# Delta rule: TensorE unrolled over the chunks of two stages, expansions by ScalarE and VectorE, transfers back and norms moved

**Profiler page.** One profiled execution on the slowest core, in us unless ns is written; L12 is line 12 of the kernel. 1 busy time (PEld: TensorE's weight loads), 2 busy tenths in 40 slices (PEclk: granted clock), 3 DMA queues, 4 the chain that ended last, 5 costly groups with the idle time before them and its releaser, 6 DMA issues. The chain is left out here.

```text
span 1637.5 us, 51189 instructions
## 1 busy us (share of the span) xinstructions
PE 1246.5 (76%) x17173; PEld 894.4 (55%) x17174; DVE 861.3 (53%) x3038; ACT 567.4 (35%) x1479; POOL 618.7 (38%) x684
## 2 busy tenths in 40 slices
PE   5760644888444829999999997088899999489994
PEld 2450534776332307777777775056576666256663
DVE  3450584746889004454545453653666664456664
ACT  3510211433431103333333332233454554433333
POOL 0030011463137744666666666154011112153443
PEclk9855555998755969999999999589899999799997
DMA  2049430000013759999999765500000000200001
GB/s 82 0 113 72 22 116 3 0 7 0 17 41 128 246 198 284 248 232 230 238 236 230 124 109 75 180 1 1 2 2 2 2 2 2 77 1 0 0 0 52
DMA packets 120955, 138.18 MB, mean 84 GB/s; under 512 B 43680, under 2 KB 105504, under 8 KB 120608
## 3 DMA queue, kind: packets, MB, share of 16 engines
q1 hardware_dynamic: 67920, 78.22, 18.9%
q0 software_dynamic: 27648, 34.21, 12.6%
q10 hardware_dynamic: 25296, 24.58, 5.2%
HBM read 140.61 MB, written 56.12 MB: 120 GB/s over the span
## 5 line engine op out<-in xcount | busy, mean ns | idle before, releaser
L1334 POOL DMA_INDIRECT sum_dram<-ex_y,ex_idx x160 | 249.0, 1556 | 161.9 <-DVE ex_y L1453 105.9
L1394 PE MATMUL ex_p_gv<-ex_w,ex_xt 128*128 x640 | 217.3, 462 | 0.0
L1405 PE MATMUL ex_p_y<-ex_w,ex_ht 128*128 x640 | 164.1, 379 | 0.0
L1448 DVE TENSOR_TENSOR ex_h<-ex_sg,ex_p_gv 128x176 f32<-128x176 f32 x160 | 54.1, 338 | 182.5 <-ACT ex_sg L1427 182.5
L1405 PEld LDWEIGHTS ex_p_y<-ex_w,ex_ht 128*128 128x128 f32 x640 | 121.5, 190 | 41.6
L1394 PEld LDWEIGHTS ex_p_gv<-ex_w,ex_xt 128*128 128x128 f32 x640 | 109.7, 192 | 34.4 <-issue 0.9
L1773 ACT ACTIVATE at_pt<-at_p_r 128x1024 f32<-128x1024 f32 (+3 forms) x128 | 89.9, 703 | 99.9 <-PE at_p_r L1850 93.7
L1726 POOL TENSOR_SCALAR_AFFINE_SELECT at_pt<-at_pt 128x512 f32<-128x512 f32 x64 | 40.6, 634 | 215.8 <-ACT at_pt L1773 215.8
L1164 POOL DMA_INDIRECT xs_dram<-ro_rows,ro_posu x96 | 93.4, 973 | 48.8 <-issue 27.4
L1850 PE MATMUL at_p_r<-at_q,ad_kt 32*128 32x128 f32 x1280 | 107.1, 295 | 0.4 <-ACT at_pt L1773 0.2
L1432 ACT ACTIVATE ex_ht<-ex_p_h 128x256 f32<-128x256 f32 x160 | 61.3, 383 | 126.1 <-PE ex_p_h L1371 126.1
(11 more groups left out here) (265 smaller groups left out, 2688.0 us busy)
## 6 DMA issues: line engine op xcount, KB each, us to landing
ex_w<-in_w_x SPq DMA_DIRECT2D x160, 608.0 KB
ex_xs<-xs_dram ACTq DMA_DIRECT2D x160, 134.5 KB, 3.8
xs_dram<-zeros SPq DMA_DIRECT2D x65, 134.5 KB, 3.1
sum_dram<-zeros SPq DMA_DIRECT2D x8, 538.0 KB, 4.5
kvb_dram<-kvb SPq DMA_DIRECT2D x4, 1024.0 KB
mkv<-kvb_dram SPq DMA_DIRECT2D x64, 64.0 KB, 6.9
cb_more<-sum_dram SPq DMA_DIRECT2D x8, 512.0 KB
sum_dram<-ex_y,ex_idx POOLq DMA_INDIRECT x160, 4.6
```

Source lines behind the costliest of these rows:

```text
L1334: pool.indirect_dma_start(sum_dram[k % NS], bass.IndirectOffsetOnAxis(idx[k % YB][:, 0:1], 0), y[k % YB][:, :], None, compute_op=ALU.add). ...
L1394: last = pe.matmul(p_gv[k % 2][:, 0:2 * FE], xt[:, k % 2, c, :], w_[:, ds(w, 1), c * 2 * FE:(c + 1) * 2 * FE].rearrange("p o f -> p (o f)" ...
L1405: last = pe.matmul(p_y[k % 2][:, 0:D], ht[:, k % 2, c, :], w_[:, ds(w, 1), own].rearrange("p o f -> p (o f)"), start=c == 0, stop=c == KF - 1)
```

**Old kernel.**

| | us |
|---|---|
| median of 3 executions (1638.36 to 1641.8) | 1639.15 |
| the profiled execution | 1639.28 |
| its span | 1637.5 |
| TensorE busy in the span | 1246.5 |
| VectorE busy | 861.3 |
| ScalarE busy | 567.4 |
| GpSimd busy | 618.7 |

**Reference program.**

```python
def _delta_rule(q, k, v, beta):
    # q,k,v: [B,H,L,Dh]; beta: [B,H,L]
    def step(S, inp):
        qt, kt, vt, bt = inp
        v_pred = jnp.einsum('bhk,bhkv->bhv', kt, S)
        delta = (vt - v_pred) * bt[..., None]
        S = S + kt[..., None] * delta[:, :, None, :]
        ot = jnp.einsum('bhk,bhkv->bhv', qt, S)
        return (S, ot)
...
q, k, v = hidden_states @ Wq, hidden_states @ Wk, silu(hidden_states @ Wv)
q, k = (l2n(q), l2n(k))                     # per head of 16
q = q * dh ** (-0.5)
beta = sigmoid(hidden_states @ Wb)
o = _delta_rule(q, k, v, beta)
o = o * rsqrt(mean(o * o, axis=-1, keepdims=True) + EPS)    # per head
o = o * o_norm_weight
return o.reshape(b, l, d) @ Wo
```

**Change tried.**

- Layout's 64 transfers back from HBM go elsewhere: 32 to SyncE's queue in the scores stage, 16 to SyncE's and 16 to ScalarE's in the invert stage. The W stage's TensorE waits for all.
- The products of beta with the identity are made by GpSimd in the project stage, in space of `mkv` that is not yet used, and TensorE's sums of them stand in one run at the start of layout.
- In scores and W, TensorE's program has the 32 chunks written out, reads `kqt` and `mkv` in place, and the copies into `ds_kq` and `dw_mk` are gone. The keys' expansion goes from VectorE to ScalarE, W's first expansion from GpSimd to VectorE, and its second is shared by ScalarE and VectorE.
- Out takes mean squares as 128 tokens x 16 heads instead of spread over all 256 channels, takes root and reciprocal of that, and spreads the result by ScalarE and a product with the identity.

```diff
+        @block.gpsimd
+        def _(pool):
+            def diagonal(n, k):
+                pool.wait_ge(b_out, n + 3)
+                pool.tensor_tensor(spare(n), beta[:, ds(n, 1), :].rearrange("p o h -> p (o h)").unsqueeze(2)
+                                   .to_broadcast([P, H, C]),
+                                   st.c("eye16").unsqueeze(1).to_broadcast([P, H, C]), ALU.mult).then_inc(bx_ok, 1)
+
+            pipeline(pool, NT, 2, (0, diagonal))
...
-            pe.sem_inc(bt_ps, 2)
+            for n in range(NT):
+                b, tb = divmod(n, TB)
+                for hg in range(HG):
+                    last = pe.matmul(p_b[:, b * HG + hg, tb * CT:(tb + 1) * CT], spare(n)[:, hg * HP:(hg + 1) * HP, :],
+                                     st.c("heads"), start=True, stop=True)
+            last.then_inc(bt_ps, 1)
             with pe.Fori(0, TB) as tb:
                 for b in range(B):
                     n, u = tb * B + b, b % 2
-                    pe.wait_ge(bx_ok, n + 1)
-                    for hg in range(HG):
-                        last = pe.matmul(p_b[:, b * HG + hg, ds(tb * CT, CT)], bx[:, u, hg * HP:(hg + 1) * HP, :],
-                                         st.c("heads"), start=True, stop=True)
-                    last.then_inc(bt_ps, 1)
...
-                    pool.wait_ge(bt_ps, n + 1)
-                    pool.tensor_tensor(bx[:, u], beta[:, ds(t, 1), :].rearrange("p o h -> p (o h)").unsqueeze(2)
-                                       .to_broadcast([P, H, C]),
-                                       st.c("eye16").unsqueeze(1).to_broadcast([P, H, C]), ALU.mult).then_inc(bx_ok, 1)
...
-                             ).then_inc(st_d, 16)
-            sp.wait_ge(st_d, 16 * TB)
-            back = kvb_dram.rearrange("(b c j) (g h) w -> h j c b g w", b=B, j=C, g=HG)
-            for h in range(HP):
-                for b in range(B):
-                    for hg in range(HG):
-                        sp.dma_start(mkv[h * C:(h + 1) * C, :, b * HG + hg, C:C + KVW],
-                                     back[h, :, :, b, hg, :]).then_inc(mkv_ld, 16)
+                             ).then_inc(stored, 16)
+
+
+def read_back(eng, kvb_dram, mkv, mkv_ld, heads):
+
+    rows = kvb_dram.rearrange("(b c j) (g h) w -> h j c b g w", b=B, j=C, g=HG)
+    for h in heads:
+        for b in range(B):
+            for hg in range(HG):
+                eng.dma_start(mkv[h * C:(h + 1) * C, :, b * HG + hg, C:C + KVW],
+                              rows[h, :, :, b, hg, :]).then_inc(mkv_ld, 16)
 
 
...
+        @block.sync
+        def _(sp):
+            sp.wait_ge(stored, 16 * TB)
+            read_back(sp, kvb_dram, mkv, mkv_ld, range(HP // 2))
+
         @block.scalar
         def _(act):
-            def copy_kq(n, u):
+            def expand_k(n, u):
                 act.wait_ge(s_ps, n + 1)
-                act.activation(kq[:, u], kqt[:, ds(n, 1), :, :, :].rearrange("p o g s i -> p (o g) s i"),
-                               ACT.Copy).then_inc(kq_ok, 1)
-
-            pipeline(act, NC_, 2, (0, copy_kq))
+                for s in range(2):
+                    act.activation(kbd[:, u, :, s, :], kqt[:, ds(n, 1), :, 0, :].rearrange("p o g d -> p (o g) d"),
+                                   ACT.Identity, scale=st.c("pair")[:, s:s + 1]).then_inc(kbd_ok, 1)
+
+            pipeline(act, NC_, 2, (0, expand_k))
 
         @block.vector
         def _(dve):
-            def expand_k(n, u):
-                dve.wait_ge(s_ps, n + 1)
-                expand(st, dve, kbd[:, u], kqt[:, ds(n, 1), :, 0, :].rearrange("p o g d -> p (o g) d"), kbd_ok)
-
...
             pe.sem_inc(s_ps, 2)
-            pe.sem_inc(m_out, 2)
-
-            def scores(n, u):
-                pe.wait_ge(kbd_ok, n + 1)
-                pe.wait_ge(kq_ok, n + 1)
-                pe.wait_ge(m_out, n + 1)
+
+            for n in range(NC_):
+                u = n % 2
+                pe.wait_ge(kbd_ok, 2 * n + 2)
+                if n > 1:
+                    pe.wait_ge(m_out, n - 1)
                 pe.sem_inc(begun, 1)
                 for g, q in tiles():
-                    last = pe.matmul(p_s[u][q, g, 0:2 * C], kbd[q, u, g, :, :], kq[q, u, g, :, :],
+                    last = pe.matmul(p_s[u][q, g, 0:2 * C], kbd[q, u, g, :, :], kqt[q, n, g, :, :],
                                      start=True, stop=True)
                 last.then_inc(s_ps, 1)
 
-            pipeline(pe, NC_, 2, (0, scores))
...
+            read_back(sp, kvb_dram, mkv, mkv_ld, range(HP // 2, 3 * HP // 4))
...
+            read_back(act, kvb_dram, mkv, mkv_ld, range(3 * HP // 4, HP))
...
-        @block.gpsimd
-        def _(pool):
-            def expand_t(n, u):
-                pool.wait_ge(w_ps, n + 1)
-                expand(st, pool, tbd[:, u], att_c[:, :, :, ds(n, 1)].rearrange("p g j o -> p g (j o)"), tb_ok)
-
-            pipeline(pool, NC_, 2, (0, expand_t))
...
-            act.sem_inc(wk_ok, 2)
-            act.sem_inc(wv_out, 1)
-            act.wait_ge(mkv_ld, 16 * HP * G)
-
-            def copy_mk(n, u):
-                act.wait_ge(x_ps, n + 1)
-                act.activation(mk[:, u], mkv[:, ds(n, 1), :, 0:C + 2 * DH].rearrange("p o g w -> p (o g) w"),
-                               ACT.Copy).then_inc(mk_ok, 1)
+            act.sem_inc(wk_dve, 2)
+            act.sem_inc(wv_out, 2)
 
             def take_w(n, u):
                 act.wait_ge(w_ps, n + 3)
-                act.wait_ge(wk_ok, n + 1)
-                act.activation(wc[:, u % 2], p_w[:, :, 0:DH], ACT.Copy).then_inc(w_out, 1)
+                act.wait_ge(wv_out, n + 1)
+                act.wait_ge(wk_dve, n + 1)
+                act.activation(wc[:, u], p_w[:, :, 0:2 * DH], ACT.Copy).then_inc(w_out, 1)
+
+            def keep_v(n, u):
                 act.activation(mkv[:, ds(n, 1), :, C + DH:C + 2 * DH].rearrange("p o g v -> p (o g) v"),
-                               p_w[:, :, DH:2 * DH], ACT.Copy).then_inc(wv_out, 1)
-
-            pipeline(act, NC_, 4, (0, copy_mk), (1, take_w))
+                               wc[:, u, :, DH:2 * DH], ACT.Copy).then_inc(wv_out, 1)
+
+            def expand_w(n, u):
+                act.wait_ge(w_out, n + 1)
+                act.wait_ge(x_ps, n + 3)
+                act.activation(wkd[:, u, :, 1, :], wc[:, u, :, 0:DH], ACT.Identity,
+                               scale=st.c("pair")[:, 1:2]).then_inc(wk_act, 1)
+
+            pipeline(act, NC_, 2, (0, take_w), (1, keep_v), (0, expand_w))
 
         @block.vector
         def _(dve):
             dve.sem_inc(x_ps, 4)
 
+            def expand_t(n, u):
+                dve.wait_ge(w_ps, n + 1)
+                expand(st, dve, tbd[:, u], att_c[:, :, :, ds(n, 1)].rearrange("p g j o -> p g (j o)"), tb_ok)
+
             def expand_w(n, u):
                 dve.wait_ge(w_out, n + 1)
                 dve.wait_ge(x_ps, n + 3)
-                expand(st, dve, wkd[:, u % 2], wc[:, u % 2], wk_ok)
+                dve.tensor_scalar(wkd[:, u, :, 0, :], wc[:, u, :, 0:DH], st.c("pair")[:, 0:1], None,
+                                  ALU.mult).then_inc(wk_dve, 1)
 
...
             pe.sem_inc(w_ps, 2)
-            pe.sem_inc(i_out, 1)
+            pe.wait_ge(mkv_ld, 16 * HP * G)
 
             def w_part(n, u):
                 pe.wait_ge(tb_ok, n + 1)
-                pe.wait_ge(mk_ok, n + 1)
-                pe.wait_ge(wv_out, n + 1)
+                if n > 0:
+                    pe.wait_ge(w_out, n)
                 pe.sem_inc(begun, 1)
                 for g, q in tiles():
-                    last = pe.matmul(p_w[q, g, 0:2 * DH], tbd[q, u % 2, g, :, :], mk[q, u, g, C:C + 2 * DH],
+                    last = pe.matmul(p_w[q, g, 0:2 * DH], tbd[q, u % 2, g, :, :], mkv[q, n, g, C:C + 2 * DH],
                                      start=True, stop=True)
                 last.then_inc(w_ps, 1)
 
             def x_part(n, u):
-                pe.wait_ge(wk_ok, n + 3)
-                pe.wait_ge(i_out, n + 1)
+                pe.wait_ge(wk_act, n + 1)
+                pe.wait_ge(wk_dve, n + 3)
+                if n > 0:
+                    pe.wait_ge(i_out, n)
                 pe.sem_inc(begun, 1)
                 for g, q in tiles():
-                    last = pe.matmul(p_x[q, g, 0:C + DH], wkd[q, u % 2, g, :, :], mk[q, u, g, 0:C + DH],
+                    last = pe.matmul(p_x[q, g, 0:C + DH], wkd[q, u % 2, g, :, :], mkv[q, n, g, 0:C + DH],
                                      start=True, stop=True)
                 last.then_inc(x_ps, 1)
 
-            pipeline(pe, NC_, 4, (0, w_part), (1, x_part))
+            pipeline(pe, NC_, NC_, (0, w_part), (1, x_part))
...
             def take_root(b, u):
+                act.wait_ge(ms_ps, b + 1)
+                if b > 1:
+                    act.wait_ge(r_ps, HG * (b - 1))
+                    act.wait_ge(wide, HG * (b - 1))
+                act.activation(r[:, u % 2], p_ms[:, :, :], ACT.Sqrt, bias=eps[:, :],
```

(149 more changed lines are left out.)

**After the run.** Slower: a run takes 1.5% more time than it did.

The changed kernel takes 1664.19 us (median of 4 executions, 1663.28 to 1666.92) against 1640.47 us (1638.36 to 1642.5) for the kernel before: a ratio of 1.0148, 95% interval 1.0128 to 1.0167. It is slower by about 24 us, or 1.5%, which is clear of the noise. The profiled execution has a span of 1662.4 us.

The account below looks back on a forecast made before the run. The prediction took TensorE's fetches of new code, 3.8 us per 16 KB packet, to bound the unrolled scores and W; -57 + 49 + 24 + 3 - 4 = +15 us and a few more gave 1656 us, range 1630 to 1682.

Parts of the forecast that it names:

- The transfers back leave the path: Layout's end: the 64 transfers back move beside scores and inversion, landed before W, so about 57 us leave the path.
- W: W stage: unrolled, all 32 chunks are new code at 3.8 us each, 122 us against 73, 49 us more.
- The rival, straight code that is fetched ahead: Scores and W: code fetched while TensorE works, W keeps 73 us, scores 42 or less; about 1575 us; faster had 0.13.
- The scores: Scores stage: 16 packets at 3.8 us, 61 us against 42, 19 us more, plus an estimated 5 us beside the transfers.
- Layout: Layout stage: the loop loses about 5 us of beta products but has them ahead of it, an estimated 3 us more.
- Out: Output stage: drops 26 us of VectorE's reciprocals but gives TensorE more small products, 4 us less.
- The chain at a lower clock: Chain stage: it starts at a lower clock, a few us more on top of the +15 us.
- Cheaper expansions and copies don't matter behind fetches: Unrolled scores and W: expansions and copies become cheaper, which doesn't matter behind instruction fetches; no size given.
- The sum: Whole kernel: -57 + 49 + 24 + 3 - 4 = +15 us, and a few more for the chain's lower clock.

**Why the prediction was right.**

The change was forecast to make the kernel 15 us slower and a few more, at 1656 us; it takes 1664.19 us against 1640.47. The chances didn't go with that: if a difference counts only from 2% on, the measured 1.5% is no difference, to which 0.07 had been given against 0.80 for slower, and by the same mark the forecast of 1656 us, 1.0% above the kernel before, was no difference either.

The main cause of the outcome is TensorE's instruction fetch. Written out for 32 chunks, the scores and W stages bring 40 more packets of 16 KB (92 against 52 in the kernel as a whole), and the two stages take 82.2 us more (scores 41.7 to 71.6, W 73.0 to 125.3): 2.06 us a packet. In W 45.3 us of it are idle time in which TensorE waited for no operand (11.4 to 56.7 us), and 12.5 us are its products at the lower clock (52.7 to 65.3 us busy); waits for data that fell away make up the difference to 52.3. With TensorE's program in both stages a loop of 2 and 4 chunks again, which left out only that each chunk reads its own operands, the kernel took 1573.78 us with 53 packets: 90 us less. With the loops, copies and expansions of the kernel before in these two stages it took 1579.56 us, with the right operands.

- **The transfers back leave the path: right.** They were to give 57 us. With them alone put back into layout, that stage took 59.7 us more, and the kernel 1705.17 us. They were also to be landed before W: the DMA engines were idle from about 228 us on and W began at 233.1. The inversion with its 32 transfers took 42.3 us, and 41.2 to 41.3 in the three other runs that had them there, against 41.4 before, so they cost nothing there that stands out of the scatter.
- **W: right.** Forecast 3.8 us for each of 32 chunks, 122 us; measured 125.3, and 120.6 with the same program for that stage in the run that had only the transfers back put back into layout. The period was read off the kernel before, where the first eight chunks of W were new code too.
- **The rival, straight code that is fetched ahead, so that the kernel takes 1575 us: it fell.** A fetch isn't fully hidden behind the 2.1 to 2.3 us of products in a packet; where no transfers run beside, 1.1 to 2.3 us are left as idle time of TensorE at each, 1.9 on average over W's 30 stops. Whether a part of each fetch is hidden, no run shows. The Trainium skill, page "Runtime: NRT & Kernel Launch", section "Instruction fetch mechanics", says that instructions come in blocks of 16 KiB, 256 of them, and the trace agrees: 0.52 MB in 32 packets for the 8,192 instructions of W. It also says that the next block is fetched while the current one runs, so that a boundary is mostly hidden. The runs don't bear the second half out: W has 56.1 us of idle time at 30 boundaries.
- **The scores: right in mechanism, the term too small.** Forecast were 61 us for the fetches and an estimated 5 us for their meeting the transfers; measured 58.1 us without transfers beside them and 71.6 with them. So the meeting cost 13.5 us (9.3 by the run that changed only W's program into a loop of 14 chunks gone through twice: its scores, with the same program and transfers, took 67.4 us), and that estimate is the step that missed most: it had a fetch every 3.8 us grow by under 1 us, and it grew to 5.0 to 6.5. The 61 us were 2.9 too many, which by chance hid a part of that.
- **Layout: 3 us more was forecast, 1.8 came,** as the run of beta products takes 13.2 us ahead of the transposes and the loop is shorter for it. Load and project, where GpSimd now expands beta, took 3.6 us more, which the forecast had at nothing; it was 2.5 to 3.6 us more in all runs with the change, and its cause wasn't isolated.
- **Out: right.** 4 us less forecast, 3.8 measured. VectorE's eight reciprocals of 3.3 us have become four of 0.54 us, and TensorE has 192 small products in the stage instead of 80. Its waits for data there fell from 15.0 to 6.9 us. That its additional products fill most of the room is argued and not isolated.
- **The chain at a lower clock: missed.** A few us were forecast; it took 65.1 and 65.0 us. The granted clock was 0.50 only in its first 4 us and 0.99 behind them (0.81 and 0.98 before).
- **Cheaper expansions and copies don't matter behind fetches: right as far as the trace shows.** In the written-out scores TensorE waited for an expansion once, at the start (3.0 us), and then only for instructions. Without fetches the two versions differ: as loops, the scores without copies took 36.0 us and with them 41.6. The waits for expansions were as long in both, though; the clock was higher without the copies (0.83 against 0.54).
- **The sum.** The stages moved 24.9 us where the terms of the forecast give 15. W had 3.3 us too little, the scores 5.9, load and project 3.6, the inversion 0.9 and out 0.2; the layout, at -57.9 us for a forecast of -57 and +3, had 3.9 too much, and this error of the other sign brought the total nearer.

Together the transfers, the beta products and the norms, with the two loops of the kernel before, gave 1579.56 us, 60 us under the kernel before. The written-out programs, with the copies gone, took that back and 25 us more.

**What to carry to other kernels.**

TensorE's instructions have a price of their own when they are new: about 2 us for each 256 on top of 2 us of small products, as measured in this kernel. Before a loop over 32 x 32 products is written out, count its instructions and look in the kernel at hand at the first passage through a loop and the later ones; if the first has stops in the middle of batches and packets on the instruction queue, straight code will be like it to the end. The copies to fixed places that such a loop needs are the smaller price: the scores took 36.0 us as a loop without them, 41.6 with them, and 71.6 written out.

Transfers that only a barrier waits for, such as the 64 here that kept SyncE for 54.9 us at the end of a stage, can be moved beside work that is a resident loop, one whose instructions have been fetched and stay: the scores as a loop took 41.6 us with the DMA engines 90% busy beside them and 41.7 us without. Beside written-out code the same transfers cost 13.5 us.

**What the runs showed of the hardware.**

- Code that has run isn't kept for good: a body of 4 packets of 16 KB ran its later passes without a stop for a fetch (no packet came from 224 to 266 us, while its last passes ran), a body of 14 packets was fetched again in its second pass, at 3.8 us a chunk as the first time, with 4.4 us of idle time at the jump back. The same page and section of the Trainium skill gives TensorE 128 KiB for instructions, which fits both, and two lines of 16 KiB in its next paragraph, which the body of 4 packets contradicts.
- Instruction fetches come more slowly beside other transfers: one every 4.5 to 6.5 us in two runs while transfers in packets of 128 bytes kept the DMA engines busy, mostly 90% or more, against one every 3.4 to 4.0 us for the same code without them.
- While the stops went on, TensorE stayed at the lower of its two clocks. In W written out the granted clock was 0.50 (1.2 GHz) from begin to end and a batch of 64 products took 1.07 us; as a loop it rose once the stops had ended, and a batch took 0.74 us.
- Freedom from stops isn't enough for the higher clock. Two versions of the scores as loops both waited about 0.44 us in front of each 128 products: one ran at a granted clock of 0.54 (2.08 us for 128), the other at 0.83 (1.53 us). What made the difference stays open.
